# Two attention layers on one core: barriers around the normalisation, order of values, maxima and heads, and the precision of the output projection

### Which function is being tuned?

```python
# B, H, W, C = 2, 48, 48, 512; _gn: group norm in 32 groups over the image
x = x + _L0_conv_ref(_gn(x), ...)
x = x + _L1_conv_ref(_gn(x), ...)

def _L0_conv_ref(x, W_qkv, b_qkv, rpb, W_proj, b_proj):
    qkv = x @ W_qkv + b_qkv
    qkv_na, qkv_self = (qkv[..., :3 * C // 2], qkv[..., 3 * C // 2:])
    x_na = na_attention(qkv_na, rpb)      # 8 heads of 32, 7x7 window, with a bias table
    x_self = self_attention(qkv_self)     # 8 heads of 32, all 2304 tokens
    return jnp.concatenate([x_na, x_self], axis=-1) @ W_proj + b_proj

def _L1_conv_ref(x, Wq, Wk, Wv, Wo, ...): # 8 heads of 64, 16 x 48 tokens
    att = (q @ k.T) / sqrt(64) + bias_t + bias_p
    att = where(causal over the 48, att, -inf)
    return (softmax(att) @ v) @ Wo
```

### What was edited?

The barriers between load, normalisation and projection go; TensorE waits for thirds of the normalised tokens on a semaphore. SyncE's wait for the stored tables moves into the first projection, and the gathering of one table behind the load's last save. The two head pairs of a neighbourhood group become one run of 72 tiles, whose first two scores, maxima and bias tables are worked inside the projection of queries and keys. The maxima of self attention's first unit stand between single tiles of values, and the last bank of values behind the first scores. The output projection uses float32 activations and weights in one product, with no split; its bias is added by VectorE together with the residual, in six pieces per tile.

```diff
@@ run_phases
                 load(b)
-                phase_end(eng, next(ends))
                 norm(b, 0)
-                phase_end(eng, next(ends))
...
                 norm(b, 1)
-                phase_end(eng, next(ends))
@@ sync
                 for row, src in ((0, sk[:, 3, 0:NG1 * CH]), (16, sk[:, 3, NG1 * CH:2 * NG1 * CH])):
                     sp.dma_start(anx_d[row:row + 16].rearrange("r h n -> (r h) n"), src.bitcast(F32))\
                         .then_inc(s_tab, 16)
-                hold(sp, s_tab, 5 * 16)
...
-                    if b == 0 and part == 1:
-                        gather_part()
                 if b == 0:
+                    gather_part()
                     gather_tables()
...
                             sp.dma_start(tt_d[h], tbl[:, h, :]).then_inc(s_tts, 16)
+                        hold(sp, s_tab, 5 * 16)
@@ tensor, proj
-                    if first and n in (0, 2):
-                        tables(n // 2)
+                    if first and n == NV - 2:
+                        tables(0)
+                    if g == 0:
+                        pe.wait_ge(s_xn, normal(b, 0, (V_BANKS[n][0] + V_BANKS[n][1]) * P))
                     values(kind, gi, n)
                 if first:
+                    tables(1)
                     pe.wait_ge(s_tt, 2)
                 for c in range(NCH):
+                    if kind == "causal" and g == 0:
+                        pe.wait_ge(s_xn, normal(b, 1, (c + 1) * CH))
...
                         last.then_inc(s_pq, 1)
+                        if kind == "na" and n in (2 * NCH - 3, 2 * NCH - 2):
+                            na_scores(b, g, n - (2 * NCH - 3))
@@ tensor, na (na_scores: the former scores, with these waits)
+                if n < RING:
+                    pe.wait_ge(s_lo, gi * (2 * NCH) + 2 * NCH - RING + 1 + n)
+                if n < NCH:
+                    pe.wait_ge(s_qc, (b * G0 + g) * (2 * NCH) + 2 * (n + 1))
...
-                for hp in range(H0 // 2):
-                    total = 2 * NT
+                total = H0 * NT
...
+                for n in range(total):
+                    if n and n + RING - 1 < total:
+                        na_scores(b, g, n + RING - 1)
...
+                    if n == 0:
+                        na_scores(b, g, 2)
+                        na_scores(b, g, 3)
+                    else:
+                        pv(n - 1)
+                pv(total - 1)
@@ tensor, selfa
-                for n in range(NV):
-                    values("self", v, n)
-                    if n == 0:
-                        pe.wait_ge(s_lo, (v + 1) * (2 * NCH))
-                        pe.wait_ge(s_one, b * (3 * G0 + G1) + 3 * (g + 1))
-                    for it in beside_values(AHEAD, n):
-                        item(*it)
-                pe.wait_ge(s_pe, v * NV + NV)
+                for n in range(NV - 1):
+                    for i in range(V_BANKS[n][1]):
+                        value_tile("self", v, n, i)
+                        if n == 0 and i == 0:
+                            pe.wait_ge(s_lo, (v + 1) * (2 * NCH))
+                        for it in ahead_self(V_BANKS[n][0] + i):
+                            item(*it)
...
                     scores(u, p)
+                    if n == 0:
+                        values("self", v, NV - 1)
@@ tensor, outp and products
-                            pe.wait_ge(s_ol, n0 * 3 + (n - 1))
+                            pe.wait_ge(s_oy, n0 * 3 + (n - 1))
...
-                        mm(bank, WoH[:, k, w], yH[:, c % 2, k, :], start=(k == 0), stop=False)
-                        mm(bank, WoH[:, k, w], yL[:, c % 2, k, :], start=False, stop=False)
-                        last = mm(bank, WoL[:, k, w], yH[:, c % 2, k, :], start=False, stop=(k == KC - 1))
+                        last = mm(SC[:, (n % 4) * 512:(n % 4) * 512 + CH], Wo[:, k, m * P:(m + 1) * P],
+                                  yT[:, c % 2, k, :], start=(k == 0), stop=(k == KC - 1))
@@ vector, norm
-                for k in range(KC):
-                    nc.vector.tensor_scalar(XN[:, k, :], XN[:, k, :], gm[:, k:k + 1], rstd[:, k:k + 1],
-                                            ALU.subtract, ALU.mult)
+                for x in range(XPARTS):
+                    part = slice(x * XW, (x + 1) * XW)
+                    for k in range(KC):
+                        ins = nc.vector.tensor_scalar(XN[:, k, part], XN[:, k, part], gm[:, k:k + 1],
+                                                      rstd[:, k:k + 1], ALU.subtract, ALU.mult)
+                    ins.then_inc(s_xn, 1)
@@ vector, outp (lows and WoL go)
-                        nc.vector.tensor_tensor(dst, src, add, ALU.add).then_inc(s_oa, 1)
+                            for x in range(TG):
+                                ins = nc.vector.scalar_tensor_tensor(
+                                    out=dst[:, :, x], in0=src[:, :, x], scalar=bproj[:, m:m + 1],
+                                    in1=add[:, :, x], op0=ALU.add, op1=ALU.add)
+                            ins.then_inc(s_oa, 1)
@@ gpsimd, proj
+                    if c == NCH - 2:
+                        hold(pool, s_qc, (b * G0 + g) * (2 * NCH) + 2 * c)
+                        na_table(b, g, 0, 0)
+                        na_table(b, g, 0, 1)
+                        hold(pool, n_tab, (b * G0 + g) * (H0 * NTAB) + 2)
```

More of the change, by code:

```diff
@@ L311, in build @@
         PHI1, PLO1 = (x[:, :].rearrange("p (s n) -> p s n", s=3) for x in (QHc, QLc))
-        xs, sk, gt = [o["xs0"], o["xs1"]], o["sk"], o["gt"]
-        yH, yL, res, WoH, WoL = o["yH"], o["yL"], o["res"], o["WoH"], o["WoL"]
+        yT, res, sk, gt = o["yT"], o["res"], o["sk"], o["gt"]
+        xs = [o["xs0"], o["xs1"]]
         YF = YT[:, :, :].rearrange("p t c -> p (t c)")
@@ L351, in build, with na_bank @@
         OV = ctx.enter_context(nc.psum_tensor("OV", [P, 512], F32))
+        def na_bank(n):
+            return (n + RING - 1) % RING * 512
         OV_NA = [OV[:, 0:P], SC[:, 4 * 512:4 * 512 + P]]
@@ L387, in build @@
         s_bn = sem("s_bn")
+        s_xn = sem("s_xn")
         s_sqr = sem("s_sqr")
@@ L466, in build, with normal @@
         ENGINES = 5
+        XPARTS = 3
+        XW = T // XPARTS
+        def normal(b, layer, tokens):
+            return (2 * b + layer) * XPARTS + -(-tokens // XW)
         SAVES = (3 + KC * NCH // 2) * 16
@@ L522, in v_bank, with ahead_self @@
         def v_bank(kind, n):
-            return VB[(n + (kind == "causal")) % 2]
+            return VB[(n + (kind != "na")) % 2]
         def ahead_causal(t):
             return AHEAD1[t:t + 1]
+        def ahead_self(t):
+            last = NT - V_BANKS[-1][1] - 1
+            return AHEAD[len(AHEAD) * max(t - 1, 0) // last:len(AHEAD) * t // last]
         def v_copy(n, t0, w):
@@ L953, in values, with na_scores @@
                     value_tile(kind, gi, n, i)
+            def na_scores(b, g, n):
+                gi, n0 = group_index("na", b, g), b * (G0 * H0 * NT) + g * (H0 * NT)
+                slot, (t, cw, cls, lo, nb) = (n // NT) % 2, NA_TILES[n % NT]
+                if n % NT == 0:
+                    pe.wait_ge(s_stk[slot], stk_base("na", b, g, slot) + (n // NT + 1) // 2 * STK_NA)
+                if n == 0:
+                    pe.wait_ge(s_pe, (gi + 1) * NV)
+                if n < RING:
+                    pe.wait_ge(s_lo, gi * (2 * NCH) + 2 * NCH - RING + 1 + n)
+                if n < NCH:
+                    pe.wait_ge(s_qc, (b * G0 + g) * (2 * NCH) + 2 * (n + 1))
+                pe.wait_ge(n_ad, n0 + (CREDIT + n - RING + 1))
+                keys = KST[:, slot, :].rearrange("p (r c) -> p r c", c=HW)[
+                    :, lo * BR:(lo + nb) * BR, COL0[cw]:COL0[cw] + BW]
+                bank = SC[:, na_bank(n):na_bank(n) + nb * BAND]
+                mm(bank, QS[:, slot, t * P:(t + 1) * P], keys, start=True, stop=True).then_inc(n_sc, 1)
@@ L955, in na @@
             def na(b, g):
-                pe.wait_ge(s_lo, (group_index("na", b, g) + 1) * (2 * NCH))
-                pe.wait_ge(s_qc, (b * G0 + g + 1) * (2 * NCH))
-                pe.wait_ge(s_pe, (group_index("na", b, g) + 1) * NV)
                 n0 = b * (G0 * H0 * NT) + g * (H0 * NT)
-                for hp in range(H0 // 2):
-                    m0 = n0 + hp * (2 * NT)
-                    total = 2 * NT
[L965 to L978, removed]
-                        if n == 0:
[L980 to L1003, removed]
@@ new lines, in na, with pv @@
+                total = H0 * NT
+                def pv(n):
+                    t, cw, cls, lo, nb = NA_TILES[n % NT]
+                    if n == 0:
+                        pe.wait_ge(s_vb, (b * G0 + g + 1) * (CW * BR * 16))
+                    pe.wait_ge(n_ev, n0 + (n + 1))
+                    pe.wait_ge(n_nr, n0 + (CREDIT + n - 1))
+                    for k in range(nb):
+                        last = mm(OV_NA[n % 2], PT[0:BAND, n % 2, k * P:(k + 1) * P],
+                                  Vb[0:BAND, cw * NB + lo + k, :],
```

(199 more changed lines are left out.)

79 lines of the change are left out of this document (10 added, 69 removed).

### Where does the old version spend its time?

One profiled execution on the slowest core, in us unless ns is written; L12 is line 12 of the kernel. 1 busy time (PEld: TensorE's weight loads), 2 busy tenths in 40 slices (PEclk: granted clock), 3 DMA queues, 4 the chain that ended last, 5 costly groups with the idle time before them and its releaser, 6 DMA issues.

```text
span 4490.7 us, 68371 instructions
## 1 busy us (share of the span) xinstructions
PE 4163.2 (93%) x23120; PEld 3270.4 (73%) x23120; DVE 2664.1 (59%) x6397; ACT 2732.8 (61%) x4639; POOL 2608.7 (58%) x2751
## 2 busy tenths in 40 slices
PE   5999999899987999999879999998999789999998
PEld 3887666666666878878859776666666668778787
DVE  3655777477755655546446557774777545546564
ACT  2755788477852646556337658885778436556472
POOL 1432888488831848557314428884888138567481
PEclk8999999999988999999989999999999899999999
DMA  6331000000024232332342400000000342332423
GB/s 197 78 85 28 24 18 11 16 18 18 10 60 138 69 109 72 106 101 74 109 145 62 105 16 18 19 9 17 18 18 9 97 111 74 108 94 82 118 65 97
DMA packets 188061, 294.26 MB, mean 66 GB/s; under 512 B 22660, under 2 KB 161890, under 8 KB 182314
## 3 DMA queue, kind: packets, MB, share of 16 engines
q1 hardware_dynamic: 185362, 285.17, 23.6%
q10 hardware_dynamic: 2352, 4.72, 0.3%
HBM read 146.89 MB, written 56.53 MB: 45 GB/s over the span
## 4 chain that ended last, share of the span: by engine, by line
PE 73%; DVE 8%; POOL 5%; ACT 5%; SPq 4%; DMA 3%; issue 2%; POOLq 0%; DVEq 0%; ACTq 0%
PE SC L882 36%; PE TP L882 18%; PE OV L882 13%; POOL QS L1874 4%; PE TP L997 3%; DVE YT L1635 2%; ACT Pb L1369 2%; DVE cmax L1641 2%; DMA QM<-QHc 2%; ACT PHI L1374 2%; SPq L683 1%; SPq L674 1%; DVE cmax L1686 1%; PE TP L1216 1%; DMA res<-res_d 1%
## 5 line engine op out<-in xcount | busy, mean ns | idle before, releaser
L1874 POOL TENSOR_TENSOR QS<-Pb,PHI 128x384 fp32r<-128x384 f32 x1344 | 1318.9, 1011 | 416.3 <-ACT PHI L1374 415.0
L1887 POOL TENSOR_TENSOR QLc<-Pb,QHc 128x384 fp32r<-128x384 f32 x1008 | 998.9, 1016 | 566.3 <-ACT QHc L1412 553.9
L1369 ACT ACTIVATE Pb<-SC 128x768 f32<-128x768 f32 x864 | 701.6, 812 | 314.0 <-PE SC L882 302.5
L1410 ACT ACTIVATE Pb<-SC 128x768 f32<-128x768 f32 (+1 forms) x528 | 414.1, 784 | 337.0 <-PE SC L882 335.8
L1374 ACT ACTIVATE PHI<-SC 128x768 fp32r<-128x768 f32 (+1 forms) x864 | 573.8, 664 | 0.0
L1641 DVE TENSOR_REDUCE cmax<-SC 128x1 f32<-128x512 f32 x732 | 459.0, 627 | 116.3 <-PE SC L882 115.8
L882 PE MATMUL SC<-XN,Wg 128*128 128x384 f32 x1536 | 502.7, 489 | 18.0 <-SPq L477 16.9
L1641 DVE TENSOR_REDUCE cmax<-TP 128x1 f32<-128x512 f32 x708 | 448.9, 634 | 110.5 <-PE TP L882 110.2
L882 PE MATMUL SC<-QS,KST 128*128 128x384 f32 x1728 | 506.6, 374 | 1.7 <-issue 1.7
L882 PE MATMUL SC<-KST,QS 96*128 96x512 f32 (+3 forms) x1020 | 433.2, 429 | 42.7 <-DVE cmax L1641 26.9
L882 PEld LDWEIGHTS SC<-XN,Wg 128*128 128x128 f32 x1536 | 292.2, 191 | 220.8 <-issue 22.8
(11 more groups left out here) (173 smaller groups left out, 8638.2 us busy)
## 6 DMA issues: line engine op xcount, KB each, us to landing
QM<-q_d SPq DMA_DIRECT2D x80, 288.0 KB, 3.8
QB<-q_d SPq DMA_DIRECT2D x72, 288.0 KB, 3.7
res<-res_d SPq DMA_DIRECT2D x96, 192.0 KB, 2.4
KB<-KA SPq DMA_DIRECT2D x96, 192.0 KB, 5.6
KST<-KH SPq DMA_DIRECT2D x48, 288.0 KB, 4.4
QB<-anx_d SPq DMA_DIRECT2D x96, 144.0 KB, 5.3
QA<-q_d SPq DMA_DIRECT2D x144, 96.0 KB, 2.6
Wg<-in_wgrp SPq DMA_DIRECT2D x17, 768.0 KB, 4.2
```

The source lines that it names most:

```text
L1369: nc.scalar.activation(dst.rearrange("p (k n) -> p k n", k=2), ST[:, n % 2, :, 0:CH], ACT.Exp).then_inc(f_ex, 1)
L1410: nc.scalar.activation(Pb[:, o:o + w * CH].rearrange("p (k n) -> p k n", k=w), ST[:, n % 2, 0:w, 0:CH], ACT.Exp).then_inc(c_ex, 1)
L1874: nc.gpsimd.tensor_tensor(PLO[:, n % 3, k * CH:(k + 1) * CH], Pb[:, o:o + CH], PHI[:, n % 3, k * CH:(k + 1) * CH].bitcast(F32), ALU.subtract)\
L1887: nc.gpsimd.tensor_tensor(PLO1[:, n % 3, k * CH:(k + 1) * CH], Pb[:, o:o + CH], PHI1[:, n % 3, k * CH:(k + 1) * CH].bitcast(F32), ALU.subt ...
```

### How fast was the old version?

| | before |
|---|---|
| median of 3 runs | 4492.15 us (4487.08 to 4492.42) |
| profiled execution, its own time | 4492.49 us |
| its span in the profile | 4490.7 us |
| TensorE matmul busy | 4163.2 us (93%) |
| VectorE busy | 2664.1 us (59%) |
| ScalarE busy | 2732.8 us (61%) |
| GpSimd busy | 2608.7 us (58%) |
| mean granted TensorE clock | 0.969 |
| chain that ended last | TensorE 73%, VectorE 8%, GpSimd 5%, ScalarE 5%, SyncE's queue 4%, DMA 3% |

### What was expected?

The prediction took TensorE, 73% of the chain that ends last, as the bound, counting idle time removed less work added. Its terms, 22 + 4 + 30 + 26 - 4 = 78 us and some more for tails, gave 4408 us, from 4385 to 4435.

### What happened to the run time?

The kernel now needs 2.2% less time.

| | before | after |
|---|---|---|
| median | 4492.11 us (4487.08 to 4492.42, 4 runs) | 4390.82 us (4388.26 to 4391.78, 4 runs) |
| profiled execution, its own time; span | 4492.49; 4490.7 us | 4391.78; 4390.0 us |
| TensorE matmul busy | 4163.2 us (93%) | 4160.4 us (95%) |
| mean granted TensorE clock | 0.969 | 0.987 |

The ratio is 0.9776, 95% interval 0.9759 to 0.9793: 101 us less. TensorE's busy time hardly moved as a whole (it grew by 26 us in the output projections and fell by 24 us in the beginnings of self attention); the time in which TensorE did nothing fell by 98 us. This is the after page's part 1 and its chain by engine.

What follows compares the result with a forecast made beforehand.

Steps and rivals of the forecast that it cites:

- the other terms: Among them, normalising in thirds, releasing the projection after one third of four 1.48 us passes: 4 us in the second image.
- Self attention: In the 37 us after the projection, mixing banks of values and maxima tile by tile saves about 6.5 us in four groups: 26 us.
- Neighbourhood attention: Early scores and four heads in a row recover some 7.5 of 7.8 idle us in each of four groups: 30 us.
- Start: A 15.69 us table-store wait and two barriers go; TensorE's real work begins near 40 instead of 64.80: 22 us saved.
- less some microseconds for tables gathered later: At the start, the deduction from the gain of beginning near 40 instead of 64.80, leaving 22 us saved.
- Output projection: Full precision adds 49 us of TensorE time, but splitting goes; 3 us less per first layer, 5 more per second: 4 lost.
- Second normalisation: Ahead of the causal projections nothing was counted, since SyncE's DMA issues still follow there.

### Why was the prediction right?

The forecast was 4408 us, faster, from 4385 to 4435; measured were 4390.82 us, 101 us less than before. The main cause is the order of self attention's beginning: with maxima by whole banks of values put back alone, the kernel took 4431.19 us, 40.4 us more. Next come, by the stages of the two traces, the neighbourhood groups with 27 us, the start with 12 and the output projections with 10. The reasoning, that a change is worth the TensorE idle time it removes less the work it adds, held for the idle time; what it left out is that the same work takes TensorE longer at a lower granted clock (32 matmuls of values took 3.59 us, and 6.17 us later in the same beginning). That the total came out within the range, 6 us above its lower end, is in part luck: self attention and the output projections gave 36 us more than forecast, the start and the other terms some 19 us less.

- *Self attention, 26 us forecast, 47.6 measured.* The forecast took TensorE's idle time in a window of 37 us, 7.9 us, as all that could be won, and expected 6.5 us of it a group. That part came out: from the last queries and keys to the first scores the idle time fell from 7.5 or 7.6 us to 1.6 in each group, 24 us together. The step that failed left the busy time as it was: it fell by another 24 us. Some 10 us of them are the clock, which was granted at 0.95, 0.84, 0.88 and 0.99 there before and at 1.00 after; 7 us are two value tiles a group that now run behind the first scores; 7 us aren't traced further. With the old order put back alone each beginning takes 29.5 us instead of 19.9, at a clock of 1.00, and the clock falls to 0.72 in the 12 us behind it. With only the last bank of values put back ahead of the first scores, the kernel took 4394.69 us, 3.9 us more, so the order of maxima and tiles is the larger part by far.
- *Neighbourhood attention, 30 us forecast, 27.4 measured.* Right. With the four heads broken into pairs again and the early start kept, the kernel took 4397.34 us and the groups were 8.3 us longer: about a third is the break, two thirds the start. The first group of an image won 5.7 us, the second 7.2 and 8.8. In the first image's first group ScalarE's load of the exponential's table, 1.28 us, had been hidden, since ScalarE then waited 3.64 us more for VectorE's first maximum; it now stands on the chain between the last copies of keys and of queries, and the first product with values comes 4.7 us after the projection's last matmul, against 3.5 us in the second group, which needs no load. The Trainium skill, "ScalarE: Activation LUTs", section "What ACT_TABLE_LOAD costs", gives about 1283 ns for such a load, and the trace agrees with 1.28 us; the same section of the Trainium skill adds about 1380 ns of drain, which the trace doesn't show, since ScalarE's next activation starts 0.01 us after the load.
- *Start, 22 us forecast, 12.5 measured.* TensorE began the values at 37.45 us, near the forecast 40. The failed step is "less some microseconds for tables gathered later": it waited 9.5 us for them and 2.3 more for VectorE to copy them. With the gathers issued earlier the kernel took 4384.75 us, 6.1 us less, and the first wait was 3.9 us; but among kernels that leave this order alone that wait is 3.3 to 11.2 us and the projection starts between 71.1 and 77.2 us, so what sets it isn't settled.
- *Output projection, 4 us lost by forecast, 10 us won.* The forecast added 49 us of TensorE time and expected the waits that went to outweigh it by 3 us in each first output, and to fall 5 us short in each second. At the full clock its arithmetic is right: a float32 tile takes 8 x 10.32/32 = 2.58 us against 12 x 8.35/48 = 2.09. The Trainium skill says in "FP8 and Floating Point Precision", section "TensorE Precision Notes", that true FP32 takes 4 passes; here a float32 product takes 0.645 us and a float32r one 0.174, a factor of 3.7. The step that failed priced the split at the full clock. In its own stages the granted clock had been 0.84 in the first outputs and 0.91 and 0.93 in the second (0.96, and 0.98 and 1.00, after), so TensorE's busy time grew by 26 us only, 9.5 in the two first outputs and 16.7 in the two second. Against that, idle time fell by 21.6 and 14.9 us. In the first outputs TensorE had waited for low parts queued behind sums and statistics on VectorE; they are 6.1 us shorter on average. In the second the split of the weights had held the first product back to 8.4 and 8.2 us after the first transposition, now 4.6 and 3.6; they are 0.9 us longer on average. With the split form put back alone these stages were 8.7 us longer in the profiled execution, and the median was 4394.51 us, 3.7 us more.
- *Second normalisation, nothing forecast, nothing won.* Without its barrier the causal projection begins 9.5 us sooner over both images, and the first causal groups are 10.6 us longer. The next fence has the chain of after there: TensorE is through most of the projection, and then SyncE's issues and the transfer of the first queries set the first maxima.

```profile
1316.68 30.76 PE SC L887 x88
...
1348.50 5.65 SPq L678
...
1354.91 10.24 DMA QM<-QHc
...
1366.27 3.32 PE TP L887 x18
```

What stays open: why the clock fell already within the beginning in three groups before, 9 us together, and only behind it when the old order was put back; no run was made for that. Nor did a run put the barriers ahead of the first projection or of the normalisations back, so those gains rest on the traces alone.

### What carries over to other kernels?

Before counting the idle time of a window as all that a better order can win, read the granted clock beside it: at 0.84, 4.7 of 26.59 "busy" us could be won as well. The same goes for the price of a change: work reckoned at the full clock costs less extra where the old form ran at 0.84. A product that costs its own engine more can still shorten a stage, when the cheaper form puts extra steps on another engine whose queue frees the buffers. And a barrier taken away ahead of work that waits for a queue of transfers only moves the wait; look up what ends the next wait before counting the gain.

### What was not expected of the hardware?

The granted clock depended on the order of the same work. In the old order TensorE waited for VectorE between banks, and the mean granted clock was 0.72 to 0.75 in the 12 us after the first scores, part of them at 1.2 GHz instead of 2.4, although TensorE was then busy for 11.64 of them. With single tiles between the maxima it stayed at 1.00 there in all four groups; with the last bank of values put back ahead of the first scores it did so in three, and was 0.86 in the fourth.

With the table gathers issued earlier each issue on SyncE took longer in the one trace of it, 1.4 to 3.2 us instead of 0.6 to 1.2. The last of them landed 18.2 us after its issue; in kernels that leave the order alone that took from 13.3 to 20.3 us.
